# The order of mask and selection on VectorE in a two-layer graph attention kernel

### What is the reference?

```python
h = relu(layernorm(x))                              # layer 0
sim = where(adj, (q @ k.T) / 8, -max)               # 4 heads
x = x + softmax(sim) @ v @ Wo + bo
h = relu(layernorm(x))                              # layer 1
m = h @ map_w.T + map_b
n = m / norm(m)                                     # by head, 8 heads
cos_adj = (n @ n.T) * ~adj > 0.1
p = softmax(where(adj, -1e10, q1 @ k1.T / sqrt(32))) * keep
a = cos_adj * p
x = x + relu((a @ sem) @ gcn_W.T / (a.sum(-1) + 1))
```

### Which lines change?

In VectorE's program the two calls at the head of a slot change places. The selection (or reciprocal) of the unit two slots back comes first, and the mask and maximum of the slot's own unit second. The instructions, their waits and the programs of the other engines stay as they are.

```diff
             for k, s, a in plan.walk():
+                if plan.lagged(a, LAG_SELECT):
+                    select(plan.lagged(a, LAG_SELECT))
                 if plan.unit_at[a]:
                     mask_and_max(plan.unit_at[a])
-                if plan.lagged(a, LAG_SELECT):
-                    select(plan.lagged(a, LAG_SELECT))
                 for key in plan.fills[a]:
                     if plan.out[key][0] == "dve":
                         empty(key)
```

### What does the profiler show before the change?

One profiled execution on the slowest core, in us unless ns is written; L12 is line 12 of the kernel. 1 busy time (PEld: TensorE's weight loads), 2 busy tenths in 40 slices (PEclk: granted clock), 3 DMA queues, 4 the chain that ended last, 5 costly groups with the idle time before them and its releaser, 6 DMA issues.

```text
span 1508.1 us, 42772 instructions
## 1 busy us (share of the span) xinstructions
PE 1458.5 (97%) x15214; PEld 1143.7 (76%) x15214; DVE 1079.1 (72%) x3417; ACT 1132.5 (75%) x2693; POOL 889.5 (59%) x1188
## 2 busy tenths in 40 slices
PE   8998999999999999999999999999999999998897
PEld 7666777787777777777777777777777777776775
DVE  5555767777777767767777676777767777777797
ACT  3555787877778787787878777787787878777687
POOL 3665756747476583756747476583756747473520
PEclk9999999999999999999999999999999999999999
DMA  4005332243213334232243223334232243213260
GB/s 140 30 2 217 101 132 98 113 155 127 113 60 135 130 127 150 87 128 88 113 155 127 113 66 120 140 127 152 87 126 87 113 155 127 114 47 154 82 238 16
DMA packets 88960, 173.19 MB, mean 115 GB/s; under 512 B 12464, under 2 KB 55984, under 8 KB 88752
## 3 DMA queue, kind: packets, MB, share of 16 engines
q1 hardware_dynamic: 88080, 168.36, 30.1%
q10 hardware_dynamic: 672, 2.10, 0.4%
HBM read 27.81 MB, written 8.39 MB: 24 GB/s over the span
## 4 chain that ended last, share of the span: by engine, by line
PE 70%; issue 8%; DVE 6%; POOL 5%; ACT 4%; SPq 4%; DMA 1%; ACTq 1%; DVEq 0%; POOLq 0%
PE work L477 16%; PE turn L457 15%; PE score L490 8%; PE work L528 7%; PE score L500 7%; PE work L534 6%; PE score L495 5%; PE work L612 3%; PE work L457 3%; SPq L371 3%; DVE prob L661 2%; ACT prob L795 2%; POOL parts L928 1%; DMA stacks<-parts 1%; POOL parts L926 1%
## 5 line engine op out<-in xcount | busy, mean ns | idle before, releaser
L661 DVE CUSTOM_DVE_ANT_0 prob<-score,mask_sb 128x512 f32<-128x512 f32 x768 | 523.0, 683 | 292.5 <-PE score L490 211.7
L795 ACT ACTIVATE prob<-prob,row_min 128x512 f32<-128x512 f32 x768 | 560.1, 729 | 86.9 <-DVE row_min L661 82.0
L804 ACT COPY prob_t<-turn 128x512 f32<-128x512 f32 x768 | 447.3, 584 | 234.7 <-PE turn L457 232.3
L457 PE MATMUL turn<-ident,prob 128*128 128x128 f32 x3072 | 463.4, 273 | 9.2 <-POOL prob L979 7.0
L457 PEld LDWEIGHTS turn<-ident,prob 128*128 128x128 f32 x3072 | 378.3, 141 | 104.2 <-POOL prob L979 15.6
L673 DVE SCALAR_TENSOR_TENSOR prob<-score,prob 128x512 f32<-128x512 f32 x512 | 350.7, 686 | 6.4 <-ACT prob L795 4.1
L979 POOL TENSOR_SCALAR prob<-prob,sum 128x512 f32<-128x512 f32 x256 | 177.5, 696 | 227.9 <-DVE sum L669 219.5
L495 PE MATMUL score<-stacks 128*128 128x512 f32 x512 | 233.1, 456 | 15.2 <-DVE row_min L661 12.1
L500 PE MATMUL score<-stacks 128*128 128x512 f32 x512 | 227.3, 447 | 2.0 <-DVE row_min L661 1.0
L500 PEld LDWEIGHTS score<-stacks 128*128 128x128 f32 x512 | 96.6, 190 | 100.9 <-issue 85.2
L795 ACT ACTIVATION_READ_ACCUMULATOR prob<-prob,row_min 128x1 f32 x768 | 149.2, 194 | 0.0
(11 more groups left out here) (106 smaller groups left out, 2064.7 us busy)
## 6 DMA issues: line engine op xcount, KB each, us to landing
stacks<-parts SPq DMA_DIRECT2D x378, 256.0 KB, 2.5
stacks<-parts SPq DMA_DIRECT2D x252, 128.0 KB, 2.4
tok<-x_dram SPq DMA_DIRECT2D x16, 512.0 KB, 4.0
adj_raw<-adj_dram SPq DMA_DIRECT2D x32, 256.0 KB, 4.9
x_kept<-x_dram SPq DMA_DIRECT2D x16, 512.0 KB, 4.3
out_dram<-x_kept SPq DMA_DIRECT2D x16, 512.0 KB, 3.1
stacks<-parts ACTq DMA_DIRECT2D x6, 256.0 KB, 3.8
stacks<-parts ACTq DMA_DIRECT2D x4, 128.0 KB, 3.8
```

Of the source, the lines that this page charges most:

```text
L457: return nc.tensor.transpose(dst, src, ident[:, :])
L661: nc.vector.tensor_tensor_reduce(out=prob[:, r, :], in0=score_bank[plan.score_ring[u.n] % SCORE_BANKS][:, :], in1=(mask0, mask1)[layer][:, ...
L795: nc.scalar.activation(prob[:, r, :], prob[:, r, :], ACT.Exp, bias=row_min[:, r:r + 1], scale=-1.0, accum_out=total).then_inc(exped, 1)
L804: nc.scalar.copy(prob_t[:, u.n % TURN_RING].rearrange("p c q -> p (c q)"), turn_bank[u.n % 2][:, :]).then_inc(turn_copied, 1)
```

### How long did it take before?

| what | value |
|---|---|
| median of 3 runs | 1508.65 us (1508.33 to 1509.99) |
| the profiled execution | 1509.9 us, span 1508.1 us |
| TensorE matmul busy (PE) | 1458.5 us, 97% of the span |
| TensorE weight loads busy (PEld) | 1143.7 us, 76% |
| VectorE busy (DVE) | 1079.1 us, 72% |
| ScalarE busy (ACT) | 1132.5 us, 75% |
| GpSimd busy (POOL) | 889.5 us, 59% |

### What was expected?

TensorE was taken to bound the kernel, busy 86.89 us of a 88.00 us body. A loss of 1.9 us a body over some 15 bodies gave 28 us at most, taken as 21 us: 1530 us, range 1513 to 1544 us.

### Faster or slower?

Run time went up by 2.8%.

The changed kernel takes 1551.7 us (median; 1551.32 to 1552.28) beside 1508.9 us of the kernel before in the same sessions. The ratio is 1.0283, with a 95% interval of 1.0268 to 1.0298: slower by 42.8 us, where 1530 us had been forecast and 1544 us was the upper end of the range.

The account below looks back on a forecast made before the run.

Parts of the forecast that it names:

- The two places that were named: Where little TensorE work hides late masks: 0.7 us at mv and 0.7 + 0.5 us at the finish, 1.9 us a body.
- the last mv projection: VectorE's emptying already holds up the mask of X1; the selection of Y0 now comes ahead too: about 0.7 us a body.
- the finishing of the older graph: Scores of Y2 wait for the mask of X1; selection adds 0.7 us, VectorE's two later operations 0.5 us a body.
- only these two places count: In most steps a TensorE projection between mask and later scores hides the delay; only two places of a body cost time.
- the ring of score banks: Scores two or three slots on wait for masks through four banks; 15 such waits before, 12.1 us in all.
- The discount: Taken off the whole program's loss, 28 us at the most, to give 21 us, as some would be absorbed.
- The sum: Loss of 1.9 us a body at mv and the finish, over some 15 bodies: 28 us at the most.
- The ends: Start and end of the program, where only one kind of unit is left: counted as unchanged.
- The way to the other side: Earlier reciprocal and selection remove 7.0 us of transposes' waits for GpSimd, masks stay hidden: 1502 us; chance of over 0.2% faster 0.10.

### Why the prediction missed the size and had the direction

In what follows a body is one pass of the kernel's loop, 48 slots of one unit of attention each. A unit is of the first layer (X0 and X1, two in each step of six slots) or of the second (Y0 to Y3). VectorE masks each unit's scores and later selects a Y unit's row by its cosines; the change puts the selection first.

**The direction and the engine were right.** The forecast said that TensorE bounds the kernel, so that another order on VectorE costs only where TensorE comes to wait for it, and that the masks of the X units are what comes late. The changed kernel takes 1551.7 us against 1508.9 us, 42.8 us more; VectorE's busy time is unchanged. With the new order in the slots of X0 and X1 undone and kept in all others, 4.5 us of the loss are left.

**The main cause.** In the slots of X0 and X1 the mask stands behind the selection of a Y unit, which lasts 0.69 us and, in the slot of X0, first waits for cosines that TensorE makes after the scores. At four places in a body the late mask ends too late for TensorE. They cost 2.57 us a body, 33 us over the thirteen bodies that are alike; with all else a body gets 2.77 us longer, 36 us over the thirteen. The new order in the slot of X1 alone costs 20.1 us, in the slot of X0 alone 14.4 us, in all other slots 4.5 us; together 39.0 of the 42.8 us. With the old order put back in five slots of a body alone, those ahead of the four places, the places lose nothing and 9.2 of the 42.8 us are left.

**The two places that were named.** The forecast gave 0.7 us a body to the last mv projection, whose emptying by VectorE stands ahead of the mask of X1, and 1.2 us to the finishing of the older graph, where two more operations of VectorE stand ahead of that mask. They measured 0.61 and 1.02 us, 1.63 us in place of 1.9 us. So the mechanism was right there and the sizes nearly so.

**The step that failed: that only these two places count.** The forecast held that "in most steps a projection of TensorE lies between and hides this", and that a cost comes only where TensorE waits for VectorE. That looks only at the ring of score banks. The late mask goes on to ScalarE, whose queue is in order too: a late exponential holds the emptying of a projection's bank, or the copy of a transpose, that stands behind it, although that work has long been ready. There TensorE waits for ScalarE, and a projection does not hide this; it is what gets hurt. Two more places came of it: 0.53 us a body where the transposes of the second layer's input wait for the bank of v0, the first layer's value projection, and 0.41 us in the first step, where transposes wait for a copy. They make 0.94 us a body, 12 us over the thirteen. For the first it was shown by moving one emptying of v0 ahead of the late exponential: the loss there went from 0.53 to 0.04 us a body and the kernel from 1551.7 to 1542.5 us. For the second the runs show that it comes of the slot of X0 (0.41 us at slot 5 with the new order in that slot alone, nothing with it in the slot of X1 alone). That it goes by ScalarE is read from the trace, and no run changed that link alone.

**The discount, and luck.** The sum was 28 us, and 7 us were taken off "as some of it will be absorbed". At the four places only 0.11 us a body came back a slot later. Still the two named places cost about 23 us (1.63 us in fourteen bodies, an estimate), near the 21 us that were left: not as anything was absorbed, but as 1.9 us and 15 bodies were both somewhat too much. That is luck. The missing half of the 42.8 us lies in what the sum did not hold.

**The ends.** They were counted as unchanged. The last two bodies lose 4.1 us. In the last one only Y units are left and VectorE is busy 41.65 of 43.50 us, so that it has little idle time to give; the same body takes 46.00 us.

**The way to the other side** was that earlier reciprocals and selections would take away the 7.0 us in which transposes wait for GpSimd's scaled rows. In four bodies this did happen, 3.5 us of such waits became 0.8 us, but the first full body has a new one of 1.7 us. In all the wait went from 7.0 to 5.7 us, a gain of 1.3 us against a loss of 42 us.

**The clock.** Two of the thirteen bodies have a short stretch at a granted clock of 0.50 behind the longest wait, which costs 2.9 us of the 36 us in this trace. The forecast had no term for it, and whether the change brings it on is open.

What stays open besides: a loss of 0.11 us a body at slot 29, one of 0.6 us at slot 39 of the last body with X units, and the 3.8 us by which the three partial changes fall short of the whole.

### What carries over to other kernels?

When two operations of an in-order engine change places, list for each of them who waits for its result, how much work of the bounding engine lies between, and go on down the chain: the next engine is in order too, and work that is ready but stands behind the late one is late as well. The Trainium skill says in "Perfetto Trace Analysis", section "Optimization Strategy", that a gap repeating on the engine that should be saturated can mean too few buffers for the next tile; here such gaps repeat body by body at the ring of four score banks, 31 waits of TensorE for 34.2 us. More banks were not tried. A big wait that moves on an engine with slack (292 us ahead of the mask, then 327 us ahead of the selection) says little about the price; the waits of the bounding engine do.

### What did the runs show of the hardware?

The loss at a place repeats almost exactly: over thirteen bodies that at slot 22 was 0.61 us each time, that at slot 11 between 0.61 and 0.62 us, that at slot 34 between 0.83 and 0.84 us. At these places partial changes add up: at slot 34 the new order cost 0.61 us in the slot of X1 alone and 0.22 us in the slot of X0 alone, and 0.83 us in both. It does not hold for whole bodies, which lose between 1.7 and 4.2 us, as the clock and the waits for GpSimd differ from body to body.

TensorE's modelled busy time rose by 6.3 us (1458.5 to 1464.8 us) with the same matmuls at a mean granted clock of 0.995 in both traces. In the two bodies with a stretch at 0.50 it rose by 1.9 us each, and in most of the other bodies by 0.2 to 0.4 us, so it is likely that some of its waiting is counted as work there.
